# Later start of GpSimd's first skip terms, and a reordered opening stage, in a six-layer kernel

### What does this kernel compute?

```python
x = x + 0.5 * ffn_A(ln(x))          # silu(x W1') * (x W3'), Hadamard transform over 2048, then W2'
x = x + attention(ln(x))            # with a layer norm, causal softmax and residual of its own
x = x + 0.5 * ffn_A(ln(x))
x = x + 0.5 * ffn_B(ln(x))          # ternary weights, 1408 hidden
x = x + state_space(ln(x))          # tanh(x B') C' + D * x    (256 states)
x = x + 0.5 * ffn_B(ln(x))
```

### What was edited?

It does four things. The number of products of zeros goes from 9 to 11. The first of the four mix splits moves from step 2 to step 3 of pass 0. In the opening, ScalarE writes the first scaled part of the last transform slice ahead of conversion 3 in place of behind it, and VectorE makes the fourth sum after four conversions in place of before them. In the state-space stage, GpSimd waits for the low part of the second state block of chunk 0 before its first skip term; before, it waited for a low part of the pass before.

```diff
-WARMING = 9
+WARMING = 11
...
-MIX_IN = (2, 4, 10, 12)
+MIX_IN = (3, 4, 10, 12)
...
             w13_split(1)
-            for m in range(1, 4):
-                convert(passes[0], m)
+            convert(passes[0], 1)
+            convert(passes[0], 2)
+            fw_scale(3, 0)
+            convert(passes[0], 3)
             act.wait_ge(table_in, 1)
-            fw_scale(3, 0)
...
             chunk()
-            pool.wait_ge(hid_ready, plan.lo_no[S_UNIT - 1, 1])
+            pool.wait_ge(hid_ready, plan.lo_no["s", 0, 1])
             state_skip(2, 0)
             state_skip(2, 1)
...
             w13_sums(1)
-            for step in range(4):
+            for step in range(3):
                 sums(passes[0], step)
             for m in range(4):
                 convert(passes[0], m)
+            sums(passes[0], 3)
```

### Where does the old version spend its time?

The page is one execution under the profiler, slowest core; times in us unless marked ns, Lnnn a source line. Parts: engine busy times, 40 slices in busy tenths (PEclk is TensorE's granted clock), DMA queues, the critical chain, the costliest instruction groups (busy, mean ns, idle before and its releaser), DMA issues.

```text
span 1713.5 us, 21587 instructions
## 1 busy us (share of the span) xinstructions
PE 1700.2 (99%) x7705; PEld 1403.8 (82%) x7705; DVE 1159.5 (68%) x1808; ACT 830.9 (48%) x1359; POOL 125.5 (7%) x185
## 2 busy tenths in 40 slices
PE   9999999999999999999999999999999998999998
PEld 7878888888888888888888888888888887888887
DVE  8977678667775655754446554457668868877866
ACT  5745544455575543434323333223556555655544
POOL 1000000000012220000000000000000234100001
PEclk9999999999999999999999999999999999999999
DMA  9785565699984000344345344444666662366765
GB/s 318 270 334 216 224 258 226 239 368 365 368 335 185 1 1 1 111 166 164 137 149 197 127 166 147 147 150 164 235 222 235 235 233 76 123 232 231 256 219 212
DMA packets 97340, 344.55 MB, mean 201 GB/s; under 512 B 10192, under 2 KB 25424, under 8 KB 91856
## 3 DMA queue, kind: packets, MB, share of 16 engines
q1 hardware_dynamic: 97232, 343.14, 55.0%
HBM read 261.83 MB, written 81.26 MB: 200 GB/s over the span
## 4 chain that ended last, share of the span: by engine, by line
PE 94%; DVE 3%; DMA 1%; issue 1%; ACT 0%; SPq 0%; ACTq 0%; DVEq 0%
PE psum L545 34%; PE psum L547 30%; PE psum L549 26%; PE psum L837 2%; PE psum L806 2%; DMA w<-w_kept 1%; DMA mix_in_raw<-mix_raw 1%; DVE x L2073 0%; DVE y L2067 0%; PE psum L1099 0%; DMA x<-in_w2a 0%; DVE w L2044 0%; DVE stats L1935 0%; DVE hid L2081 0%; DVE xc_lo L2028 0%
## 5 line engine op out<-in xcount | busy, mean ns | idle before, releaser
L545 PE MATMUL psum<-xc_hi,w 128*128 128x512 f32 x1544 | 606.1, 393 | 1.0 <-ACT psum L1388 0.5
L547 PE MATMUL psum<-xc_lo,w 128*128 128x512 f32 x1544 | 601.8, 390 | 0.0
L549 PE MATMUL psum<-xc_hi,w 128*128 128x512 f32 x928 | 361.6, 390 | 0.0
L545 PEld LDWEIGHTS psum<-xc_hi,w 128*128 128x128 f32 x1544 | 290.0, 188 | 68.6 <-issue 6.1
L545 PE MATMUL psum<-w,hid 128*128 128x512 f32 x864 | 338.7, 392 | 4.6 <-DVE xc_lo L2329 4.3
L547 PEld LDWEIGHTS psum<-xc_lo,w 128*128 128x128 f32 x1544 | 290.2, 188 | 58.6
L549 PE MATMUL psum<-w,hid 128*128 128x512 f32 x864 | 337.7, 391 | 0.0
L2057 DVE TENSOR_TENSOR x<-psum,x 128x512 f32<-128x512 f32 x256 | 173.3, 689 | 149.0 <-PE psum L549 148.4
L547 PE MATMUL psum<-w,hid 128*128 128x512 f32 x544 | 212.8, 391 | 0.0
L2081 DVE TENSOR_TENSOR hid<-sg,hid 128x512 fp32r<-128x512 f32 x216 | 149.4, 702 | 83.6 <-ACT hid L1409 81.6
L549 PEld LDWEIGHTS psum<-xc_hi,w 128*128 128x128 f32 x928 | 174.3, 188 | 36.4
(11 more groups left out here) (169 smaller groups left out, 2023.5 us busy)
## 6 DMA issues: line engine op xcount, KB each, us to landing
w<-w_kept SPq DMA_DIRECT2D x93, 896.0 KB, 6.6
w<-w_kept SPq DMA_DIRECT2D x130, 512.0 KB, 7.2
w<-w_kept SPq DMA_DIRECT2D x57, 640.0 KB, 4.3
w_kept<-w SPq DMA_DIRECT2D x16, 1792.0 KB, 7.5
w<-w_kept SPq DMA_DIRECT2D x93, 256.0 KB, 4.4
w_kept<-prep SPq DMA_DIRECT2D x12, 1792.0 KB, 7.8
w_kept<-w SPq DMA_DIRECT2D x16, 512.0 KB, 6.5
w_kept<-prep SPq DMA_DIRECT2D x12, 512.0 KB, 9.1
```

Of the source, the lines that this page charges most:

```text
L545: pe.matmul(out, a_hi, b_hi, start=start, stop=False, skip_group_check=onto)
L547: last = pe.matmul(out, a_hi, b_lo, start=False, stop=stop and zero == "a", skip_group_check=onto)
L549: last = pe.matmul(out, a_lo, b_hi, start=False, stop=stop, skip_group_check=onto)
```

### What were the times without the change?

| what | value |
|---|---|
| median of 3 runs | 1714.5 us (1710.0 to 1718.1) |
| profiled execution: its own time | 1715.33 us |
| profiled execution: span | 1713.5 us |
| TensorE matmuls busy | 1700.2 us, 99% |
| VectorE busy | 1159.5 us, 68% |
| ScalarE busy | 830.9 us, 48% |
| GpSimd busy | 125.5 us, 7% |
| mean granted TensorE clock | 0.998 |
| HBM traffic | 344.55 MB moved, mean 201 GB/s |

### What was expected?

The prediction took TensorE to bound the kernel, busy 1700.2 of 1713.5 us. Its terms, 3.4 us (wait), 2.6 us (clock) and 0 us (opening), summed to 6.0 us: 1714.5 - 6.0 = 1708.5 us, range 1703.5 to 1714.5.

### Did it help?

Change in run time: -0.37%.

The changed kernel takes 1708.75 us (median of 20 runs, 1706.86 to 1710.44), the kernel before 1716.22 us (median of 20 runs beside them, 1709.22 to 1719.37). The ratio is 0.9963, 95% interval 0.9954 to 0.9973: about 6.3 us less. The two medians lie 7.5 us apart, since the median of before falls among the larger of the two groups described next; the smaller number is the average gain.

A forecast was written before the change was run, and what follows sets the result against it.

The forecast's parts named there:

- The sum: Whole kernel: 3.4 us from the wait plus 2.6 us from the clock make 6.0 us, taken off 1714.5 us.
- The cause it named: State-space stage: VectorE is late with xc_lo because GpSimd's first skip products slow its six operations; 4.3 us TensorE wait.
- TensorE bounds the kernel; only its waits and its low clock count.: Whole kernel: TensorE is busy 1700.2 of 1713.5 us, so changes count only where it waits or runs slowly.
- The wait shrinks from 4.3 to about 0.9 us, 3.4 us saved.: State-space stage: VectorE reaches xc_lo some 4 us sooner; its statistics come first and limit the saving to 3.4 us.
- 2.6 us come back from the clock.: After the wait: 12 matmuls started in 5 us where some 22 usually start; about 2.6 us if the clock stays up.
- The opening gives 0 us in all: Opening: extra products of zeros, reordered sums and conversions, and the later first mix split together give 0 us.
- the feared wait for the second load: First pass: with one stage between the first two mix splits, ScalarE may wait for the second load, cancelling 0.5 us.
- It would end slower if skip products slowed the statistics and low parts they now overlap.: State-space stage: the 4.3 us wait would stay; with a second mix load 5 us late as well, about 1720 us.

### Why was the prediction right, and where it was not?

The forecast of 1708.5 us, within 1703.5 to 1714.5 us, met the measured 1708.75 us, in part by luck, as told under "The sum". The cause it named is the main cause: GpSimd's first skip products, which read SBUF, held up VectorE operations with two SBUF inputs, by 1.10 us for each GpSimd operation that got in between (1.78 us in place of 0.68 us), and TensorE waited 4.3 us for the low parts behind them and then ran for 5 us at a granted clock of 0.50, that is 1.2 GHz. When the first two skip terms were made for half of the columns alone, the loss of VectorE and TensorE's wait were halved (0.55 us for each operation, a wait of 2.1 us). With the later start of GpSimd alone the kernel took 1710.06 us beside 1715.34 us (ratio 0.9978), and with that start and the opening changes 1708.75 us beside 1716.22 us (ratio 0.9963).

- **"TensorE bounds the kernel; only its waits and its low clock count."** Right. The additions and low parts became 4.38 us shorter, and TensorE's stage by 6.78 us, wait and clock together.
- **"The wait shrinks from 4.3 to about 0.9 us, 3.4 us saved."** Undersized. The statistics that VectorE does first fit under TensorE's transposes, and no wait was left: the first product started at 1438.35 us, right behind them.
- **"2.6 us come back from the clock."** The size was right for the profiled execution (6.78 - 4.3 = 2.5 us), though the figures named for it, 12 matmuls in 5.0 us at 0.227 us each, make 2.3 us; those twelve in fact took 5.3 us, from 1441.67 to 1446.96 us, which makes 2.6 us. And it is not a constant. Two executions had a wait of 2.1 us: the one with two small GpSimd operations ahead of the first skip product kept the clock at 1.00 and lost nothing more, the one with half of the columns left out of two skip terms fell to 0.66 and lost 1.5 us. That the wait brings the low clock rests on such pairs. A kernel with 19 matmuls in the place of the wait took 1714.9 us (ratio 1.0005), and its one trace had nothing to wait for, so it didn't settle this.
- **That the wait of the one trace stands for every execution.** This was assumed without being said, and is wrong. In two profiled executions with the old start (with the opening changes alone, and with the 19 matmuls) the two engines met the other way: GpSimd's product took 4.05 us, VectorE lost nothing, and there was no wait for it. Such an execution takes some 1710 us without the 19 matmuls, the other kind some 1717 us; by their times, 18 of 72 runs of the kernel before were of the first kind, though none of them was traced. So the average gain of the later start was not 6.8 us, but that times the share of slowed executions.
- **"The opening gives 0 us in all."** Failed: about 1.3 us. With the opening changes alone both groups of times lay 1.2 to 1.4 us lower (1709.1 against 1710.3 us, 1715.5 against 1716.9 us), and the full change (1708.75 us) lies 1.3 us under the later start alone (1710.06 us), or 1.0 us when each is set against the lower group of before beside it (1710.0 and 1710.3 us). One part is seen in the traces: the wait of 0.5 to 0.8 us behind ScalarE's copy L1388, present in every profiled kernel with the first mix split in step 2, is gone in both with it in step 3. The load for ScalarE's split was late by 1.8 us before, and the feared wait for the second load came to 0.3 us. In the first 10 us TensorE's waits for ScalarE and VectorE came to 0.7 to 1.8 us in the six traces with 9 products of zeros and to 0.3 us in the two with 11, but the first product of a low part began at 7.8 to 8.3 us in the six and at 7.55 and 8.19 us in the two, so no clear gain is seen there. Which edit gives the rest was not tried. A single trace is too coarse for it: TensorE reached the state-space stage 1.46 us earlier than before with the opening changes alone, and 0.87 us later in the trace of the full change.
- **The sum.** In the comparison with the full change 15 of 20 runs of before were in the upper group, 6.6 us above the lower: 0.75 x 6.6 + 1.3 = 6.2 us, against the measured 6.3 us. The forecast's 6.0 us came near because one term was too large on average (the wait taken as always there) and another too small (the opening). That is luck, and so is how near the time itself came: the forecast started from 1714.5 us, the median of 3 runs, where 20 runs gave 1716.22 us, and took off 6.0 us, where the medians differ by 7.5 us.
- **"It would end slower if skip products slowed the statistics and low parts they now overlap."** They did not: two statistics took 1.28 us and two low parts read from PSUM 1.29 us under GpSimd's products.

The Trainium skill describes this in "SBUF — State Buffer", section "Who interferes with whom": VectorE and GpSimd share a port pair that is locked, not divided, an operation of VectorE with both inputs in SBUF contends there with GpSimd's reads, and "Issue order, not op shape, decides who blocks." The traces agree that one of the two waits: either VectorE's operations of 0.68 us took 1.78 us, or GpSimd's product of 1.3 us took 4.05 us. On the last point they go further than the sentence: with GpSimd's start alike to 0.01 us (0.79 us behind the first addition in both), they show both outcomes, so the order in which the two started did not decide it here.

Open: what tips an execution to one side. GpSimd's start was the same to within the trace's resolution in a slowed and in an unslowed execution, and the share of the unslowed ones differed between comparisons (5 of 20, 12 of 29, 1 of 23). The last two were taken on different chips; whether the share hangs on the chip was not tried.

### What carries over to other kernels?

When the repeated times of a kernel fall into groups, look for two engines that compete for one resource at a fixed place, before taking one trace's wait as the price: the average gain is what such a meeting costs, times the share of the runs that have it. Put GpSimd's SBUF work where VectorE does statistics or reads PSUM, and not beside a run of VectorE operations with two SBUF inputs that TensorE waits for. And price a TensorE wait with what the clock may add behind it, here 0 to 2.6 us.

### What did the runs show of the hardware?

- A GpSimd product (128x512, both inputs in SBUF) that met six back-to-back VectorE operations with two SBUF inputs was either held up until all six were over (4.05 us in place of 1.3 us), though VectorE passed from one operation to the next four times meanwhile, or got in, after which the engines took turns, four GpSimd operations against four of VectorE's. I had expected one shared slowing, the same in each execution.
- VectorE's statistics (one SBUF input) and its subtraction with one input in PSUM ran at about full speed beside GpSimd: 1.28 and 1.29 us for two, against 1.27 and 1.26 us without it.
- TensorE's granted clock behind an idle time of 2.1 us, which followed 16 transposes: once 1.00 throughout, once 0.66 over the next 5 us; behind 3.2 and 4.3 us, after the same transposes, it was 0.50.
